# Three chains in a three-phase period in place of two interleaved chains in a float32 cross-attention encoder

## What was changed

Three chains take turns. In each period one unit is projected, the unit before it attends, and the unit before that is normalized and fed forward; a unit so takes three periods. Tiles that live longer than a phase exist once per chain (three), tiles of one phase exist once, and the eight PSUM banks belong to phases rather than chains. A round is three batches and nine periods: 21 rounds, and one batch more that passes alone through nine periods of a last round. The relus of queries and values are all on ScalarE, the masked keys all on GpSimd. Matmuls, transposes and their operand types are as before. Staging of the weights and the bias uses the tiles of the probabilities.

```diff
-TURN_ORDER = [0, 1, 3, 2]
...
-    ROUNDS = batches // 2
+    CHAINS = 3
+    ROUNDS = batches // CHAINS
+    ALONE = batches % CHAINS
...
+        prob = sb("prob", [P, ST, HEADS, S])
+        prob_t = sb("prob_t", [P, HEADS, ST, S])
...
-        ps = [ctx.enter_context(nc.psum_tensor(f"ps_{c}", [P, 4, 512], F32)) for c in "ab"]
+        ps = ctx.enter_context(nc.psum_tensor("ps", [P, 8, 512], F32))
+        BANK_MIX = 2
+        BANK_NATURAL, BANK_ROW, BANK_AL_X = 4, 4, 4
+        BANK_Q, BANK_V = 5, 5
+        BANK_K, BANK_AL_SCORES = 6, 6
+        BANK_ZT, BANK_FF = 7, 7
...
+        def unit(it, l, c):
+            if isinstance(it, int):
+                if it < 0 or it > ROUNDS or (it == ROUNDS and c >= ALONE):
+                    return None
...
-            def attention(c, l, it, *between):
-                ...
-                for name in ["natural", "queries", "keys", "values_a", "scores_a", "scores_rest", "scores_b", "values_b",
-                             "turn_a", "turn_b", "mix"]:
-                    do(name, c, it, l)
-                    if name == ("natural" if l else "queries"):
-                        others("first")
-                    others(name)
+            def period(it, l, c):
+                def at(back):
+                    k = l * CHAINS + c - back
+                    return unit(it + k // PER_ROUND if k < 0 or k >= PER_ROUND else it, k % PER_ROUND // CHAINS, k % CHAINS)
+                project, attend, feed, coming, aligned = at(0), at(1), at(2), at(-1), at(2)
+                if coming is not None and coming.l > 0:
+                    coming = None
+                if aligned is not None:
+                    aligned = unit(aligned.it + 1, 0, aligned.c) if aligned.l == 0 else None
+                step("align_split", aligned)
+                step("scores_0", attend)
+                step("maxes_0", attend)
+                step("scores_1", attend)
+                step("spread", feed)
+                step("exps_0", attend)
+                step("maxes_1", attend)
+                step("natural", project)
+                step("center", feed)
+                step("exps_1", attend)
+                step("queries", project)
+                step("keys", project)
+                step("encode_first", coming)
+                step("norm", feed)
+                step("turn_0", attend)
+                step("turn_1", attend)
+                step("turn_2", attend)
+                step("turn_3", attend)
+                step("row", project)
+                step("norm_parts", feed)
+                step("values", project)
+                step("align_scores", aligned)
+                step("align_probs", aligned)
+                step("feed", feed)
+                step("align_turn", aligned)
+                step("leak", feed)
+                step("encode", feed)
+                step("mix", attend)
+                step("align_out", aligned)
...
+            for c in range(CHAINS):
+                first = unit(0, 0, c)
+                for name in ("align_split", "align_scores", "align_probs", "align_turn", "align_out"):
+                    do(name, first)
+            do("encode_first", unit(0, 0, 0))
+            rounds(0)
+            with fori(0, ROUNDS - 2) as it:
+                rounds(it + 1)
+            rounds(ROUNDS - 1)
+            rounds(ROUNDS)
+            for c in range(2):
+                period(ROUNDS + 1, 0, c)
...
+            def scores_1(u):
+                pe.wait_ge(att_rd, u.n * ST)
+                scores(u, 1)
+            def turn(u, j):
+                pe.wait_ge(p_rd, u.n * (2 * HEADS) + (HEADS + j + 1))
...
+            def values(u):
+                pe.wait_ge(q_rd, u.n + 1)
...
+            def row(u):                                          # GpSimd
+                pool.wait_ge(kraw_rd, u.n * DT + DT)
+                pool.wait_ge(row_rd, u.n + 1)
+                for m in range(DT):
+                    pool.tensor_tensor(kt[u.c][:, m, 0:n], kt_raw[:, m, 0:n], keep_row[:, 0:n], ALU.mult).then_inc(kt_rd, 1)
```

More of the change, by code:

```diff
@@ L42 @@
 ISSUE_ORDER = [0, 2, 1, 3]
-TURN_ORDER = [0, 1, 3, 2]
+@dataclass
+class Unit:
+    it: object
+    c: int
+    l: int
+    n: object
+    before: object
+    b: object
 def build_program(nc, x_t, ctx_t, ctx_n, w_align, w_qkvf, columns, bv_row, identity, out_t):
@@ L52, in build_program @@
     DH = D // HEADS
-    ROUNDS = batches // 2
+    CHAINS = 3
+    ROUNDS = batches // CHAINS
+    ALONE = batches % CHAINS
     CTX_PAD = T_CTX + T_CTX % 2
     VH = DH + 1
-    assert D == 2 * P and S == 2 * P and DH == 64 and batches % 2 == 0 and T_CTX < P
-    CHAINS = range(2)
+    assert D == 2 * P and S == 2 * P and DH == 64 and ALONE == 1 and T_CTX < P and ROUNDS > 3
+    PER_ROUND = CHAINS * LAYERS
     with ExitStack() as ctx:
@@ new lines, in build_program @@
+        xt = sb3("xt", [P, DT, S])
+        ctx_keep = sb3("ctx_keep", [P, 1])
+        ctx_keep_bf = sb3("ctx_keep_bf", [P, 1], BF16)
+        x0 = sb3("x0", [P, DT, S])
+        enc_t = sb3("enc_t", [P, DT, S])
+        enc_hi = sb3("enc_hi", [P, DT, S], F32R)
+        enc_lo = sb3("enc_lo", [P, DT, S], F32R)
+        enc_n = sb3("enc_n", [P, ST, D])
+        enc_sum = sb3("enc_sum", [P, ST])
+        keep_q = sb3("keep_q", [P, ST])
+        qt = sb3("qt", [P, DT, S])
+        kt = sb3("kt", [P, DT, S])
@@ new lines, in build_program @@
+        v = sb3("v", [P, ST, HEADS, VH])
+        xt_hi = sb("xt_hi", [P, DT, S], F32R)
+        xt_lo = sb("xt_lo", [P, DT, S], F32R)
+        c_sum = sb("c_sum", [P, 1])
+        align_nmax = sb("align_nmax", [P, ST])
+        align_sum = sb("align_sum", [P, ST])
+        align_rsum = sb("align_rsum", [P, ST])
+        align_e = sb("align_e", [P, ST, T_CTX])
+        align_p = sb("align_p", [P, ST, T_CTX])
+        align_pt = sb("align_pt", [P, S])
+        cw = sb("cw", [P, D])
+        th = sb("th", [P, DT, S])
@@ new lines, in build_program @@
+        res = sb("res", [P, ST, D])
+        bn = sb("bn", [P, ST, 6])
+        mv = sb("mv", [P, ST, 2])
+        var = sb("var", [P, ST])
+        std = sb("std", [P, ST])
+        std_eps = sb("std_eps", [P, ST])
+        rstd = sb("rstd", [P, ST])
+        z = sb("z", [P, ST, D])
+        ln_t = sb("ln_t", [P, DT, S])
+        ln_hi = sb("ln_hi", [P, DT, S], F32R)
+        ln_lo = sb("ln_lo", [P, DT, S], F32R)
+        ff = sb("ff", [P, DT, S])
+        final = sb("final", [P, DT, S])
+        stage_w = prob_t[:]
@@ L166, in build_program @@
[L166 to L172, removed]
@@ L178, in build_program @@
[L178 to L195, removed]
+        batch_in = sem3("batch_in")
@@ L208, in build_program @@
[L208 to L213, removed]
-        def run_steps(fori, do):
[L220 to L241, removed]
-            def attention(c, l, it, *between):
[L244 to L247, removed]
-                for name in ["natural", "queries", "keys", "values_a", "scores_a", "scores_rest", "scores_b", "values_b",
-                             "turn_a", "turn_b", "mix"]:
-                    do(name, c, it, l)
-                    if name == ("natural" if l else "queries"):
-                        others("first")
-                    others(name)
[L256 to L260, removed]
-            def chain_round(it, it_before, last):
-                coming = [] if last else [it + 1]
-                before = [] if it_before is None else [it_before]
-                attention(A, 0, it, *[tail(B, 2, i) for i in before], align_b(it), *[split(A, i) for i in coming])
-                attention(B, 0, it, *[align_a_attention(i) for i in coming], tail(A, 0, it))
-                attention(A, 1, it, tail(B, 0, it))
-                attention(B, 1, it, tail(A, 1, it))
-                attention(A, 2, it, tail(B, 1, it))
-                attention(B, 2, it, tail(A, 2, it), *[align_a_output(i) for i in coming], *[split(B, i) for i in coming])
-            alone(split(A, 0), align_a_attention(0), align_a_output(0), split(B, 0))
-            chain_round(0, None, False)
-            with fori(0, ROUNDS - 2) as it:
-                chain_round(it + 1, it, False)
-            chain_round(ROUNDS - 1, ROUNDS - 2, True)
-            alone(tail(B, 2, ROUNDS - 1))
@@ new lines, in bank2, with step, rounds @@
+        def bank2(b):
+            return ps[:, b].rearrange("p (m s) -> p m s", m=2)
+        def run_steps(fori, do):
+            def period(it, l, c):
[7 more added lines that the diff above has]
+                    aligned = unit(aligned.it + 1, 0, aligned.c) if aligned.l == 0 else None
+                def step(name, u):
+                    if u is not None:
+                        do(name, u)
+                step("align_split", aligned)
[27 more added lines that the diff above has]
+                step("align_out", aligned)
+            def rounds(it):
+                for l in range(LAYERS):
+                    for c in range(CHAINS):
+                        period(it, l, c)
```

(284 more changed lines are left out.)

639 lines of the change are left out of this document (219 added, 420 removed).

## What the kernel has to compute

```python
def align(ctx, x):                                   # B=64: ctx (77,256), x (256,256)
    attn = softmax(einsum('bsd,btd->bst', x, ctx))
    ti = einsum('bst,btd->bsd', attn, ctx)
    return tanh(concat([x, ti], -1) @ trans_W + trans_b) + x

def mha_layer(q, k, v, Wq, bq, Wk, bk, Wv, bv, gamma, beta):      # 4 heads of 64
    Q, K, V = relu(q @ Wq + bq), relu(k @ Wk + bk), relu(v @ Wv + bv)
    scores = einsum('hbqd,hbkd->hbqk', heads(Q), heads(K)) / sqrt(64)
    scores = where(sum(k, -1) == 0, NEG, scores)                  # key mask
    attn = softmax(scores) * sign(abs(sum(q, -1)))                # query mask
    out = merge(einsum('hbqk,hbkd->hbqd', attn, heads(V))) + q
    return gamma * (out - mean(out)) / (std(out, ddof=1) + 1e-8) + beta

q, k, v = align(ctx, x), ctx, ctx
for i in range(3):
    enc = mha_layer(q, k, v, ...layer i...)
    enc = leaky_relu(enc @ Wff[i] + bff[i], 0.2) + enc
    q, k, v = enc, enc, enc
```

## The kernel as it stood

| | |
|---|---|
| median of 3 runs | 3280.29 us (3279.1 to 3291.09) |
| the profiled execution, its span | 3280.7 us |
| TensorE (PE) busy | 3038.3 us, 93% |
| TensorE weight loads (PEld) busy | 2717.8 us, 83% |
| VectorE (DVE) busy | 2435.2 us, 74% |
| ScalarE (ACT) busy | 1886.8 us, 58% |
| GpSimd (POOL) busy | 1017.7 us, 31% |
| mean granted TensorE clock | 0.977 of full speed |
| chain that ended last | PE 48%, issue 18%, ACT 12%, DVE 11%, POOL 10% |

### Its profile

How to read it: one execution, slowest core, us unless ns; L and a number is a source line. 1 busy time by engine, 2 the same in 40 slices (tenths; PEclk the granted TensorE clock), 3 DMA queues, 4 the chain that set the end, 5 groups by cost and what they waited for, 6 DMA issues and landing times.

```text
span 3280.7 us, 68107 instructions
## 1 busy us (share of the span) xinstructions
PE 3038.3 (93%) x23552; PEld 2717.8 (83%) x23552; DVE 2435.2 (74%) x7899; ACT 1886.8 (58%) x5569; POOL 1017.7 (31%) x1284
## 2 busy tenths in 40 slices
PE   5999999999999999999999999999999999999998
PEld 4888888888888888888888888888888888888887
DVE  5777777777777777777777777777777777777777
ACT  3556555555555555555555556555565555555554
POOL 1323333233332333332333223333322333233322
PEclk9999999999999999999999999999999999999999
DMA  2000000000000000000000000000000000000000
GB/s 70 14 9 14 17 17 17 9 9 17 17 17 9 9 17 17 17 12 9 14 17 17 17 9 9 17 17 17 10 10 14 17 17 12 9 14 17 17 7 7
DMA packets 62291, 49.26 MB, mean 15 GB/s; under 512 B 20450, under 2 KB 62114, under 8 KB 62116
## 3 DMA queue, kind: packets, MB, share of 16 engines
q1 hardware_dynamic: 62116, 47.69, 4.8%
HBM read 30.89 MB, written 16.78 MB: 15 GB/s over the span
## 4 chain that ended last, share of the span: by engine, by line
PE 48%; issue 18%; ACT 12%; DVE 11%; POOL 10%; DMA 0%; POOLq 0%; SPq 0%; DVEq 0%; ACTq 0%
PE ps_a L501 7%; PE ps_b L338 4%; PE ps_a L338 4%; PE ps_b L340 4%; PE ps_b L339 4%; PE ps_b L501 4%; PE ps_a L481 3%; PE ps_a L340 3%; PE ps_a L339 3%; POOL enc_lo_a L668 2%; PE ps_a L510 2%; ACT ln_t_a L620 2%; PE ps_b L454 2%; PE ps_b L481 2%; PE ps_b L510 2%
## 5 line engine op out<-in xcount | busy, mean ns | idle before, releaser
L501 PE MATMUL ps_b<-v_b,prob_t_b 128*128 128x65 f32 (+1 forms) x2560 | 315.9, 276 | 5.3 <-DVE prob_t_b L809 0.9
L501 PEld LDWEIGHTS ps_b<-v_b,prob_t_b 128*128 128x128 f32 (+1 forms) x2560 | 302.0, 192 | 19.3 <-DVE prob_t_b L809 13.9
L501 PE MATMUL ps_a<-v_a,prob_t_a 128*128 128x65 f32 (+1 forms) x2560 | 309.9, 276 | 0.0
L597 ACT ACTIVATE prob_a<-ps_a,nmax_a 128x256 f32<-128x256 f32 (+1 forms) x768 | 265.7, 429 | 68.7 <-DVE nmax_a L787 68.7
L501 PEld LDWEIGHTS ps_a<-v_a,prob_t_a 128*128 128x128 f32 (+1 forms) x2560 | 299.3, 192 | 7.2 <-issue 0.2
L597 ACT ACTIVATE prob_b<-ps_b,nmax_b 128x256 f32<-128x256 f32 (+1 forms) x768 | 262.5, 430 | 47.6 <-DVE nmax_b L787 47.6
L675 POOL TENSOR_TENSOR enc_t_a<-ff_a,ln_t_a 128x256 f32<-128x256 f32 x128 | 97.6, 780 | 517.8 <-DVE ff_a L891 517.8
L675 POOL TENSOR_TENSOR enc_t_b<-ff_b,ln_t_b 128x256 f32<-128x256 f32 x128 | 95.6, 765 | 494.1 <-DVE ff_b L891 494.1
L454 PE MATMUL ps_a<-kt_a,qt_a 64*128 64x256 f32 (+1 forms) x1536 | 215.1, 363 | 29.8 <-DVE kt_a L773 29.5
L787 DVE TENSOR_REDUCE nmax_a<-ps_a 128x2 f32<-128x512 f32 (+1 forms) x384 | 206.8, 559 | 35.7 <-PE ps_a L454 35.7
L787 DVE TENSOR_REDUCE nmax_b<-ps_b 128x2 f32<-128x512 f32 (+1 forms) x384 | 204.3, 560 | 35.7 <-PE ps_b L454 35.7
(11 more groups left out here) (232 smaller groups left out, 9559.8 us busy)
## 6 DMA issues: line engine op xcount, KB each, us to landing
xt_a<-in_x_t SPq DMA_DIRECT2D x32, 256.0 KB
xt_b<-in_x_t SPq DMA_DIRECT2D x32, 256.0 KB
out_t<-final_a SPq DMA_DIRECT2D x32, 256.0 KB, 2.2
out_t<-final_b SPq DMA_DIRECT2D x32, 256.0 KB, 2.2
stage_w<-in_w_qkvf SPq DMA_DIRECT2D x6, 512.0 KB, 4.2
ct_a<-in_ctx_t SPq DMA_DIRECT2D x32, 77.0 KB
cn_a<-in_ctx_n SPq DMA_DIRECT2D x32, 77.0 KB
ct_b<-in_ctx_t SPq DMA_DIRECT2D x32, 77.0 KB
```

Source lines behind the costliest of these rows:

```text
L501: mm = pe.matmul(ps[c][:, BANK_MIX + s, h * VH:(h + 1) * VH], prob_t[c][0:n, j, b, s * P:(s + 1) * P], v[c][0:n, b, h, :], start=b == 0, s ...
L597: act.activation(prob[c][:, s, j, 0:n], bank2(c, 2 * s + j // 2)[:, j % 2, 0:n], ACT.Exp, bias=nmax[c][:, s, j:j + 1]).then_inc(p_rd[c], 1)
```

## A guess before measuring

TensorE was taken to bound the kernel: 3038 us busy, plus idle of 48 (loop), 80 (last batch) and 55 (start), plus 15 for lower clock, less 20 for steadier feeding, gives 3216 us; predicted 3215, between 3140 and 3290.

## Timing with the edit

Change in run time: +13.5%.

The kernel after takes 3721.49 us, median of 4 runs (3711.21 to 3729.7), against 3279.69 us: 1.1347 times, interval 1.1314 to 1.138. The forecast was 3215 us.

A forecast was written before the change was run, and what follows sets the result against it.

The forecast's parts named there:

- the list of the waits that are left: TensorE's loop: only the second score half still waits, for VectorE to drain the mix banks; 0.25 us a unit, 48 us.
- The sum: Whole kernel: TensorE's busy 3038 us plus 48, 80, 15 and 55 us, less 20 us, giving 3216 us.
- steadier feeding: TensorE's matmuls that follow a wait: fewer waits should shorten them, about 20 us off.
- The way to slower: Loop: single tiles and in-order queues cause new waits, 0.7 us a unit, 3302 us; slower by over 0.5% had chance 0.16.
- The last batch, alone: End of kernel: one batch with empty neighbours, 125 us holding 48 us of work, 80 us idle, 15 us for lower clock.
- the old tail's 21 us: End of the kernel before: last tail running alone, 8.84 us of TensorE work at clock 0.65; basis for the last batch.
- The start: Start of kernel: 32 of the first 40 us idle before; three alignments run alone make that about 55 us.

## Afterwards

### Why the prediction was wrong

**Main cause.** The split of the normalized rows into high and low parts stands on VectorE behind the key-mask step of another unit. TensorE therefore waits 1.74 us in each of the 192 units before the feed-forward projection, 333 us in all, and these gaps also lower its granted clock (mean 0.977 before, 0.886 after). Swapping that one pair of steps, so that the split goes first, takes the changed kernel from 3721 to 3220 us; the kernel before took 3280 us beside the former and 3273 us beside the latter. The wait falls from 333.2 to 56.5 us, and the mean clock rises to 0.958. The idle time alone does not make up the loss: with the wait left in place and filled with 12 unused matmuls, the clock came back (mean 0.954) and 126 us with it. How the 501 us of the swap divide between clock and wait beyond that was not separated; in the spans, idle time falls by 217 us and, with the same number of matmul records, busy time by 272 us.

**The step that failed** is the list of the waits that are left: the prediction said that in the new order only the second half of the scores still waits for VectorE, and allowed 0.25 us a unit, 48 us, for it. That wait measured 42.7 us; what was missing is the 333.2 us of the wait for the split rows. The prediction followed the links that the kernel before waits for. Of these the masked keys (29.5 to 3.5 us) and the low parts of the encoding (52.8 to 2.5 us) did come off; the rows z did not (56.8 to 67.7 us). It did not follow the chain from the transposed rows to the feed, where the kernel before showed hardly any wait (3.6 us). In the new order that link follows a chain over three engines: TensorE's transposes of the probabilities, two copies and the mask row on ScalarE, the mask on VectorE, the split. Its cover in layers 1 and 2 is the values projection, 14 matmuls about 0.12 us apart, some 1.6 us (half as many in layer 0, and where an alignment is due its scores as well), and the prediction priced neither the chain nor this cover. (The records last 281 ns each but overlap; their start-to-start distance is what counts as cover.)

**TensorE's busy time is no floor.** The sum took 3038 us of busy time and allowed 20 us less for steadier feeding and 15 us more for the clock, 3033 us, and 183 us of idle time. Measured were 3179 us busy and 531 us idle with the gaps, and 2907 us busy with the pair swapped, with the same 23552 matmul records. Busy time grows when the clock falls. It also holds breaks: records of 281 ns that start 0.12 us apart overlap, so a break shorter than the overlap leaves no idle time. From 1500 to 2500 us the kernel before has 938.0 us of busy time for 7310 records, 128 ns each at a clock of 0.98, and the swapped order 922.3 us for 7537, 122 ns each at 0.97: less, and not by the clock.

**The way to slower** that the prediction named, new waits from in-order queues, is what happened, but it was priced at 0.7 us a unit and 3302 us. The one link cost 1.74 us a unit, and the prediction put a lower clock only at the end, none in the loop.

**The ends.** The last batch, alone, was estimated at 125 us from the old tail's 21 us (nine stages of 21 us would be 189 us; the step between is not given): 48 us of work, some 80 us idle and 15 us for the clock. It takes 110 us in the changed kernel. With the pair swapped, the last 110.6 us have 65.3 us of TensorE work, 45 us idle, at a clock of 0.81: the idle time was overestimated, the work with its lower clock was about right. The start, put at 55 us idle, has 44 us idle in its first 110.

**That 3215 us meets the 3220 us of the swapped order** is partly luck. There the loop still idles about 1.2 us a unit (313.5 us less the two ends, over 192), not 0.25, and the whole idle time is 71 us more than before, where the forecast had 59 us less; the gain over the kernel before comes from busy time, 131 us less.

### What to carry to other kernels

When an order of steps is shared by in-order engines, follow every operand of the bottleneck engine's next step back through each queue, including operations of other units that merely stand ahead of it, and compare that with the start-to-start time of the work that covers it. An operand that caused no wait in the old order deserves the same trace. A short gap repeated in every period can cost more than its length, through the clock; filling it with unused matmuls is a quick way to see whether the clock is part of that cost.

### What the runs showed of the hardware

VectorE operations took longer here beside GpSimd's multiply of the keys, small ones too. In the changed kernel a 128x2 operation of the key mask runs beside it and takes 611 ns; with the mask operations moved behind the split of the normalized rows it takes 161 ns, and the split, now beside the multiply, grows: its 128x256 casts from 280 to 491 ns in the mean (the longest 835 ns), its 128x256 subtractions from 411 to 611 ns (the longest 958 ns). The Trainium skill, "SBUF — State Buffer", section "Who interferes with whom", says that casts in a two-port mode and operations with two SBUF inputs contend with GpSimd. The 128x2 operation and the subtraction, with two inputs each, agree with this; whether the cast ran in a two-port mode no run shows.

With the pair swapped, TensorE still shows 18 waits of about 1.8 us on "issue" (31.8 us) at the scores, about 146 us apart, close to once in a turn of the loop; the kernel before shows none. The page's instruction queue q8 moves 228 packets (3.74 MB) in this order and 17 (0.28 MB) in the kernel before. Whether the two belong together was not tried.
